# The second pair's third query product ahead of the third per-head scores, in place of behind the first transposes

## The chip, the cores and the metric

One Trainium2 chip. The program runs on eight cores, each of which computes 4 of the 32 batch elements; no core waits for another. The time is device microseconds of the slowest core. The engines of a core are TensorE (PE in the profile, its weight loads PEld), VectorE (DVE), ScalarE (ACT), GpSimd (POOL) and SyncE (SP), which issues the transfers.

## The reference

Two blocks of attention and feed-forward on `x` and `ctx_1024`, each (32, 128, 128) in float32. The case is about the second attention, with 16 heads of 64:

```python
x = x + xattn_top32(_layernorm(x), ctx)         # first attention, top 32 of the scores
x = x + ffn(_layernorm(x))                      # 64 small networks of 16 hidden units
xn = _layernorm(_layernorm(x), ln_gamma, ln_beta)
q = (xn @ w_q).reshape(B, SQ, 16, 64)           # the product that is moved is part of this
k, v = split(ctx @ w_kv)
attn = softmax(einsum('bqhd,bkhd->bhqk', q * 64**-0.5, k))
out = einsum('bhqk,bkhd->bqhd', attn, v).reshape(B, SQ, 1024)
x = x + (out @ w_out + b_out) * tanh(gate)
x = x + moe(_layernorm(x))                      # 8 experts of 512, the best 2 for each token
```

## The kernel before, in words

A core holds its four batch elements as `x` (128 x 512), and works on them in two pairs of 256 columns. Each engine has one program written out by hand, and the engines meet at semaphores alone; the order in which each engine's program lists its work is the order in which it is done.

**The query product.** The queries of the second attention, `qT`, are 8 chunks of 128 rows by 512 columns. `queries(d)` (first pair) and `queries_1(d)` (second pair) compute the chunks 2d and 2d + 1 for one pair, d from 0 to 3: six f16 matmuls of 256 columns each (high and low parts of weights and inputs), lines 558 to 562 and 576 to 580. The result goes to the PSUM bank `FILL[d % 2]`, bank 6 or 7. So each product waits for the copy of the product before the last: `queries_1(2)` waits for `q_copy1` at 1, `queries_1(3)` for `q_copy1` at 2. The copies of the second pair, `copy_q1(d)` at line 1225, are all VectorE's; of the first pair ScalarE has two and VectorE has two (line 1220).

**The heads.** The attention is cut into eight units n (batch element j, half g of the heads), each unit into two tiles u = 2n and 2n + 1 of 128 x 512. For a unit:

- `scores(n)` on TensorE, 16 f32 matmuls (line 597) into the banks 2(n % 2) and 2(n % 2) + 1. From n = 2 on it waits until the exponentials of the tiles that lie in these banks are done: `c_exp` at 2n - 2. `scores(2)` thus waits for tile 1. `scores(0)` to `scores(3)` need the first pair's queries alone; `scores(4)` is the first to need the second pair's.
- `maxima(u)` on VectorE (line 1201), `exps(u)` on ScalarE (line 927), `reciprocal(u)` on VectorE (line 1209), the normalising product on GpSimd (line 395, `c_norm`).
- `turn_p(u)` on TensorE, four f32 transposes (line 608) into bank 4 or 5, and `copy_p(u)` on VectorE (line 1216).
- `values(n)` on TensorE, 16 f32 matmuls (line 622) into bank 6. `values(0)` waits for `c_tc` at 2 (the copies of the first two transposes) and, since bank 6 is that of the query products, for `q_copy1` at 4: all four copies of the second pair's queries.
- `copy_o(n)` on ScalarE (line 937), and `project(n)` on TensorE (line 639) into bank 7.

VectorE's program around the change is, with no other instruction between:

```python
copy_q1(0); reciprocal(0); maxima(2); maxima(3); reciprocal(1); copy_q1(1)
maxima(4); copy_p(0); reciprocal(2); maxima(5); copy_q1(2)
copy_p(1); reciprocal(3); copy_q1(3)
copy_p(2); reciprocal(4); maxima(6); reciprocal(5); maxima(7); copy_p(3)
```

ScalarE does `exps(0)` to `exps(5)` one after another here, a weight conversion, and then `copy_o(0)`. GpSimd normalises tile after tile, with conversions of expert weights in between (lines 318 to 337). All loads that these instructions need have been issued by SyncE before; there is none in this stretch. After the attention come the experts (lines 645 to 647, 695 to 697), which take TensorE to the end.

Of the kernel before, what the change touches and what calls it, by code (L numbers as in the profile page):

```python
# [83 lines left out]
def build(nc, t, out):  # L84
    with ExitStack() as ctx:
# [6 lines left out]
        def blk(a, j, n=1):  # L92
            return a[:, P * j:P * (j + n)]
# [103 lines left out]
        def bank(b):  # L197
            return ps[:, b, :]

        def pair(a, p):  # L200
            return a[:, HALF * p:HALF * (p + 1)]
# [205 lines left out]
        def _(pe):  # L407
# [157 lines left out]
            def queries_1(d):  # L565

                if d == 0:
                    pe.wait_ge(q_copy, 2)
                    pe.wait_ge(xq_hi, 2)
                elif d == 1:  # L570
                    pe.wait_ge(q_copy0, 2)
                else:
                    pe.wait_ge(q_copy1, d - 1)
                for i in range(2):
                    dst, w = blk(bank(FILL[d % 2]), JP * i, JP), slice(P * (2 * d + i), P * (2 * d + i + 1))
                    pe.matmul(dst, wqhi[:, w], pair(xhi, 1), start=True, stop=False)
                    pe.matmul(dst, wqlo[:, w], pair(xhi, 1), start=False, stop=False)
                    if d == 0:
                        pe.wait_ge(xq_lo, 2)
                    ins = pe.matmul(dst, wqhi[:, w], pair(xlo, 1), start=False, stop=True)  # L580
                ins.then_inc(q_mm1, 1)

            def scores(n):
                j, g = divmod(n, 2)

                if n < 2:
                    pe.wait_ge(q_copy, n + 1)
                    pe.wait_ge(q_copy0, n + 1)
                elif n == 2 * JP:
                    pe.wait_ge(q_copy1, CH // 2)  # L590
                if n >= 2:

                    pe.wait_ge(c_exp, 2 * n - 2)
                for a in range(4):
                    for e in range(2):
                        r = slice(DH * e, DH * (e + 1))
                        ins = pe.matmul(blk(bank(2 * (n % 2) + e), a), qT[r, 4 * g + a, P * j:P * (j + 1)],  # L597
                                        kT[r, 4 * g + a, P * j:P * (j + 1)], start=True, stop=True)
                        if a == 3:
                            ins.then_inc(c_s, 1)  # L600

            def turn_p(u):

                pe.wait_ge(c_norm, u + 1)
                if u >= 2:
                    pe.wait_ge(c_tc, u - 1)
                for a in range(4):
                    ins = pe.transpose(blk(bank(PT[u % 2]), a), blk(pr[:, u % 4, :], a), ident)  # L608
                ins.then_inc(c_t, 1)
# [134 lines left out]
            queries_1(0)  # L744
            scores(1)
            queries_1(1)
            scores(2)
            turn_p(0)
            queries_1(2)
            turn_p(1)  # L750
            queries_1(3)
            for n in range(1, UNITS - 1):
# [763 lines left out]
```

## Time and profile before

| | |
|---|---|
| Median of 3 runs | 126.67 us (126.53 to 126.7) |
| The profiled execution | 126.75 us, its slowest core's span 125.0 us |
| Spans of the eight cores | 124.2 to 125.0 us |
| Busy share of the span | TensorE 94%, VectorE 81%, ScalarE 83%, GpSimd 50% |
| From 37 to 52 us | TensorE 14.28 of 15 us, VectorE 13.96, ScalarE 13.46, GpSimd 12.35 |

The rows are of core 7, the slowest. A TensorE instruction's duration covers its way through the array; how closely matmuls follow one another is read from their starts. In the timelines a row with xN holds N instructions that follow closely, and the bracket at its end is the engine's idle time ahead of it and what ended it. In the chain of waits each row is what the end waited for at that time.

### The profile page before, as it was taken

The numbers are of one execution on the slowest core, as the hardware profiler recorded it, in microseconds if no ns is written. First come the engines' busy times: TensorE is split into PE (matmuls) and PEld (weight loads), VectorE is DVE, ScalarE is ACT, GpSimd is POOL, SyncE is SP. The second block draws the span as 40 slices with busy tenths as digits, with TensorE's granted clock in tenths as the row PEclk, the third lists the DMA queues.
The fourth block names the chain that finished last, engine by engine and source line by source line (L and its number), as shares of the span: only waits on it lengthen the run. The fifth ranks groups of instructions, "written<-read, shape, count | busy, mean of one in ns | idle before, by whom it ended". The sixth has DMA issues, their size and how long they took to land.

```text
span 125.0 us, 3339 instructions; the slowest of 8 cores (124.2 to 125.0 us)
## 1 busy us (share of the span) xinstructions
PE 117.4 (94%) x1180; PEld 93.0 (74%) x1180; DVE 101.5 (81%) x303; ACT 103.4 (83%) x294; POOL 62.0 (50%) x84
## 2 busy tenths in 40 slices
PE   6997999889999999999999999999999999999992
PEld 2365634454358688788888788999999899999991
DVE  0866998389498989979889967999998998767782
ACT  4158977898869899958989986999999999999930
POOL 2026788799949849987899689502100000000000
PEclk9999999999999999999999999999999999999999
DMA  4996087999900000000000000000000000100001
GB/s 102 222 213 215 7 262 164 288 293 337 333 18 0 8 0 0 0 8 0 0 8 0 0 0 5 0 0 0 5 3 5 0 0 6 42 3 5 0 0 42
DMA packets 4564, 8.10 MB, mean 65 GB/s; under 512 B 636, under 2 KB 1476, under 8 KB 4548
## 3 DMA queue, kind: packets, MB, share of 16 engines
q1 hardware_dynamic: 4548, 7.90, 22.5%
q8 instruction: 9, 0.15, 0.5%
q14 instruction: 7, 0.06, 0.2%
HBM read 7.63 MB, written 0.26 MB: 63 GB/s over the span
## 4 chain that ended last, share of the span: by engine, by line
PE 67%; DVE 16%; ACT 8%; POOL 5%; issue 2%; DVEq 0%
PE ps L695 6%; PE ps L645 6%; PE ps L697 6%; PE ps L696 6%; PE ps L646 6%; PE ps L647 6%; PE ps L639 5%; PE ps L449 5%; PE ps L608 5%; PE ps L622 4%; PE ps L597 4%; ACT pr L927 3%; DVE work L1095 3%; DVE top L1085 3%; POOL pr L395 2%
## 5 line engine op out<-in xcount | busy, mean ns | idle before, releaser
L927 ACT ACTIVATE pr<-ps,nmax 128x128 f32<-128x128 f32 x64 | 22.6, 402 | 3.3 <-DVE nmax L1201 3.3
L395 POOL TENSOR_TENSOR pr<-pr,prec 128x512 f32<-128x512 f32 x16 | 16.6, 1041 | 5.5 <-DVE prec L1209 5.5
L645 PE MATMUL ps<-xhi,w1hi 128*128 128x256 f16 x64 | 17.5, 273 | 0.2 <-issue 0.2
L992 ACT ACTIVATE kT<-ps,cols_sb 128x256 f32<-128x256 f32 x44 | 17.2, 476 | 0.4 <-PE ps L647 0.2
L646 PE MATMUL ps<-xlo,w1hi 128*128 128x256 f16 x64 | 17.4, 273 | 0.0
L647 PE MATMUL ps<-xhi,w1lo 128*128 128x256 f16 x64 | 17.4, 273 | 0.0
L927 ACT ACTIVATION_READ_ACCUMULATOR pr<-ps,nmax 128x1 f32 x64 | 15.5, 242 | 0.0
L695 PE MATMUL ps<-w2hi,kT 128*128 128x128 f16 x88 | 15.3, 219 | 0.1
L697 PE MATMUL ps<-w2hi,kT 128*128 128x128 f16 x88 | 15.3, 219 | 0.0
L696 PE MATMUL ps<-w2lo,kT 128*128 128x128 f16 x88 | 15.3, 219 | 0.0
L1340 DVE TENSOR_TENSOR kT<-kT 128x1024 f16<-128x1024 f32 x10 | 12.2, 1221 | 2.9 <-ACT kT L1005 2.9
L1216 DVE COPY pts<-ps 128x512 f32<-128x512 f32 x16 | 11.0, 685 | 3.3 <-PE ps L608 3.2
L1005 ACT ACTIVATE kT<-kT 128x1024 f16<-128x1024 f32 x11 | 11.6, 1058 | 0.8
L1201 DVE TENSOR_REDUCE nmax<-ps 128x4 f32<-128x512 f32 x16 | 10.7, 673 | 0.4 <-PE ps L597 0.3
L608 PE MATMUL ps<-wa_sb,pr 128*128 128x128 f32 x64 | 10.2, 281 | 0.0
L597 PE MATMUL ps<-kT,qT 64*128 64x128 f32 x128 | 9.3, 284 | 0.5 <-ACT pr L927 0.3
L597 PEld LDWEIGHTS ps<-kT,qT 64*128 64x128 f32 x128 | 7.8, 187 | 2.2 <-issue 1.6
L639 PE MATMUL ps<-wo_sb,oT 128*128 128x128 f32 x64 | 8.9, 285 | 0.4 <-ACT oT L937 0.2
L1356 DVE SCALAR_TENSOR_TENSOR vA<-ps,gw,vA 128x128 f32<-128x128 f32 x28 | 8.6, 344 | 0.7 <-PE ps L697 0.7
L695 PEld LDWEIGHTS ps<-w2hi,kT 128*128 128x128 f16 x88 | 8.7, 99 | 0.3 <-issue 0.3
L622 PE MATMUL ps<-pts,vC 128*64 128x128 f32 x128 | 8.8, 279 | 0.0
L639 PEld LDWEIGHTS ps<-wo_sb,oT 128*128 128x128 f32 x64 | 7.7, 191 | 1.3 <-ACT oT L937 0.4
(188 smaller groups left out, 342.2 us busy)
## 6 DMA issues: line engine op xcount, KB each, us to landing
w1raw<-w SPq DMA_DIRECT2D x8, 256.0 KB, 8.5
w2raw<-w SPq DMA_DIRECT2D x8, 256.0 KB, 9.5
wk_sb<-wk SPq DMA_DIRECT2D x2, 256.0 KB, 5.9
wv_sb<-wv SPq DMA_DIRECT2D x1, 512.0 KB, 8.4
wq_sb<-wq SPq DMA_DIRECT2D x1, 512.0 KB, 4.2
wo_sb<-wo SPq DMA_DIRECT2D x1, 512.0 KB, 10.0
wa_sb<-wa SPq DMA_DIRECT2D x2, 192.0 KB, 5.5
rows_sb<-rows SPq DMA_DIRECT2D x1, 320.0 KB, 7.6
```

Of the source, the lines that this page charges most:

```text
L395: pool.tensor_tensor(pv, pv, prec[:, u % 4, :].unsqueeze(2).to_broadcast([P, 4, P]), ALU.mult).then_inc(c_norm, 1)
L597: ins = pe.matmul(blk(bank(2 * (n % 2) + e), a), qT[r, 4 * g + a, P * j:P * (j + 1)], kT[r, 4 * g + a, P * j:P * (j + 1)], start=True, sto ...
L608: ins = pe.transpose(blk(bank(PT[u % 2]), a), blk(pr[:, u % 4, :], a), ident)
L639: ins = pe.matmul(blk(bank(OUT), j % JP), oT[:, j % 2, c, :], wo[:, c, :], start=(c == 0), stop=(c == CH - 1))
L645: pe.matmul(dst, wh, ah, start=True, stop=False)
L646: pe.matmul(dst, wh, al, start=False, stop=False)
L647: return pe.matmul(dst, wl, ah, start=False, stop=True)
L695: pe.matmul(result(s, i), hh, w2hi[:, e, w], start=(c == 0), stop=False)
L696: pe.matmul(result(s, i), hh, w2lo[:, e, w], start=False, stop=False)
L697: ins = pe.matmul(result(s, i), hl, w2hi[:, e, w], start=False, stop=(c == HC - 1))
L927: ins = act.activation(blk(pr[:, u % 4, :], a), blk(bank(u % 4), a), ACT.Exp, scale=-1.0, bias=nmax[:, u % 4, a:a + 1], accum_out=psums[:, ...
L992: act.activation(hid[s % 3][:, c, :], bank(L1[c])[:, 0:HALF], ACT.Gelu, scale=1.0 / W1SCALE, bias=cols[:, C_MB1 + k:C_MB1 + k + 1]).then_i ...
```

## The change

One call in TensorE's program moves up by two places: `queries_1(2)` stood behind `scores(2)` and `turn_p(0)`, and stands ahead of both. Its six matmuls, their weight loads and its wait (`q_copy1` at 1) move together. Nothing else is different, on no engine.

```diff
             queries_1(0)
             scores(1)
             queries_1(1)
+            queries_1(2)
             scores(2)
             turn_p(0)
-            queries_1(2)
             turn_p(1)
             queries_1(3)
             for n in range(1, UNITS - 1):
```

## Rows read from the trace of the kernel before

**Rows 1.** The page: its head, and busy time by engine.

```profile
span 125.0 us, 3339 instructions; the slowest of 8 cores (124.2 to 125.0 us)
PE 117.4 (94%) x1180; PEld 93.0 (74%) x1180; DVE 101.5 (81%) x303; ACT 103.4 (83%) x294; POOL 62.0 (50%) x84
```

**Rows 2.** Chain of waits, 44 to 52 us: start, length, what.

```profile
44.10 1.16 PE ps L597 x16
...
49.27 1.08 PE ps L622 x16
...
50.38 0.70 ACT oT L937
...
51.12 1.16 PE ps L639 x8
```

**Rows 3.** Chain of waits, 58 to 67 us.

```profile
58.58 0.70 ACT oT L937
...
60.96 1.04 POOL pr L395
...
66.47 0.66 PE ps L608 x4
```

**Rows 4.** Timeline of TensorE's matmuls: start, length, line, operands, count.

```profile
41.87 1.16 PE L597 MATMUL ps<-kT,qT 64*128 64x128 f32 x16 [0.22 <-DVE qT L1220]
...
43.52 0.27 PE L580 MATMUL ps<-xlo,wqhi 128*128 128x256 f16 x1
...
44.10 1.16 PE L597 MATMUL ps<-kT,qT 64*128 64x128 f32 x16 [0.31 <-ACT pr L927]
...
45.19 0.66 PE L608 MATMUL ps<-wa_sb,pr 128*128 128x128 f32 x4
...
45.69 0.27 PE L576 MATMUL ps<-xhi,wqhi 128*128 128x256 f16 x1
...
46.34 0.60 PE L608 MATMUL ps<-wa_sb,pr 128*128 128x128 f32 x4
...
47.32 0.27 PE L580 MATMUL ps<-xlo,wqhi 128*128 128x256 f16 x1
...
47.52 1.16 PE L597 MATMUL ps<-kT,qT 64*128 64x128 f32 x16
...
48.62 0.65 PE L608 MATMUL ps<-wa_sb,pr 128*128 128x128 f32 x4
49.24 1.09 PE L622 MATMUL ps<-pts,vC 128*64 128x128 f32 x16
```

**Rows 5.** Timeline of VectorE.

```profile
41.04 0.68 DVE L1220 TENSOR_SCALAR qT<-ps 128x512 f32<-128x512 f32 x1
...
42.23 0.68 DVE L1225 TENSOR_SCALAR qT<-ps 128x512 f32<-128x512 f32 x1
...
44.32 0.66 DVE L1225 TENSOR_SCALAR qT<-ps 128x512 f32<-128x512 f32 x1
45.29 0.69 DVE L1201 TENSOR_REDUCE nmax<-ps 128x4 f32<-128x512 f32 x1 [0.31 <-PE ps L597]
...
48.44 0.66 DVE L1225 TENSOR_SCALAR qT<-ps 128x512 f32<-128x512 f32 x1
49.31 0.69 DVE L1216 COPY pts<-ps 128x512 f32<-128x512 f32 x1 [0.21 <-PE ps L608]
```

**Rows 6.** Timeline of TensorE's weight loads, at `scores(3)`.

```profile
47.52 0.97 PEld L597 LDWEIGHTS ps<-kT,qT 64*128 64x128 f32 x16 [0.21 <-issue]
```

**Rows 7.** Timeline of GpSimd: the second, third and fourth normalisation.

```profile
44.48 1.04 POOL L395 TENSOR_TENSOR pr<-pr,prec 128x512 f32<-128x512 f32 x1 [0.36 <-DVE prec L1209]
46.75 1.04 POOL L395 TENSOR_TENSOR pr<-pr,prec 128x512 f32<-128x512 f32 x1 [1.23 <-DVE prec L1209]
...
48.86 1.04 POOL L395 TENSOR_TENSOR pr<-pr,prec 128x512 f32<-128x512 f32 x1
```

**Rows 8.** Timeline of ScalarE: the end of the fourth exponentials.

```profile
46.54 0.29 ACT L927 ACTIVATION_READ_ACCUMULATOR pr<-ps,nmax 128x1 f32 x1
```

## The prediction

> **What bounds the kernel now.** I read the views from the outside in. First the page's head and its list of busy engines: TensorE is busy for 94% of the span, ScalarE for 83% and VectorE for 81% [rows 1]. An average over stages like that says only that TensorE is the likely setter of the end, so the next view is the chain of waits. The reader should look there at the stretch from 44.10 to 51.12 us, in which the moved product lies. The chain goes back-to-back along TensorE from the third per-head scores at 44.10 to the end of the first values at 50.35, then over ScalarE's scaled copy at 50.38 to the first projection at 51.12 [rows 2]. It goes on along TensorE to the copy at 58.58, crosses GpSimd from 60.96, and is back on TensorE at 66.47 [rows 3]. So what delays `values(0)` delays the end, as everything after it hangs on it; what makes TensorE's work before it shorter helps only if nothing else holds `values(0)`.
>
> That "if" is the question, and the chain can't answer it, since it names one predecessor for each step. So the third view is the timeline by engine. On TensorE the reader should see two things [rows 4]. Before `scores(2)` at 44.10 there is a hole: the last matmul of `queries_1(1)` starts at 43.52, and the scores wait for ScalarE's exponentials. After it there is no hole: transposes at 45.19, `queries_1(2)` at 45.69, transposes at 46.34, `queries_1(3)`, `scores(3)` at 47.52, transposes at 48.62, `values(0)` at 49.24. On VectorE [rows 5] there is a second, equally tight line: it idles 0.31 us for `scores(2)` to end, starts the row maxima of them at 45.29, and then runs eight instructions with no idle time between them, the last of which is `copy_q1(3)`, 48.44 to 49.10. `values(0)` waits for that copy (`q_copy1` at 4). How long does TensorE take to start after such a copy? The first pair's copy at 41.04 ends at 41.72 [rows 5], and the scores that wait for it start at 41.87 [rows 4]: 0.15 us. 49.10 + 0.15 = 49.25, and `values(0)` started at 49.24. So TensorE's queue and VectorE's queue arrive at `values(0)` together, within 0.01 to 0.04 us; both lines start at `scores(2)`.
>
> **The change part by part.** Nothing is added or removed: six f16 matmuls of 256 columns with their weight loads change their place on TensorE, with the wait for `q_copy1` at 1. No DMA, no instruction of another engine is moved.
>
> The wait first. `q_copy1` at 1 comes from the second pair's first copy on VectorE, 42.23 to 42.91 [rows 5], while the array isn't free for the product before 43.63 (below). The bank that the product writes, `FILL[0]`, is the one this copy reads, and nothing else uses it then. I cost the wait at nothing. If it weren't met, `scores(2)` would be queued behind it, and with it everything named below.
>
> The length of the product: it starts at 45.69 and the transposes behind it at 46.34 [rows 4], so 0.65 us for six, 0.11 each.
>
> The new place. `queries_1(1)` leaves the array free at 43.52 + 0.11 = 43.63. `scores(2)` may start at 44.10, so the hole is 0.47 us, and the product is 0.65 us long. It doesn't fit: it runs from 43.63 to 44.28, 0.18 us past the point at which the scores may start. To this comes the handover from an f16 product to the f32 scores. It is seen once with nothing to wait for: the last matmul of `queries_1(3)` starts at 47.32 and `scores(3)` at 47.52 [rows 4], 0.20 us in place of 0.11, so 0.09 more. Today this handover before `scores(2)` is hidden in the hole. `scores(2)` then starts at 44.28 + 0.09 = 44.37, 0.27 us late. From both sides: 0.18 if the handover costs nothing, 0.33 if the product behind a product also pays what a product behind transposes pays (45.69 - 45.19 = 0.50 for four transposes of 0.11, so 0.06). I take 0.27, the nearest row being the same two kinds of instruction in the same order.
>
> The trace shows that the weights of `scores(3)` begin to load at 47.52, with the matmul itself and after 0.21 us without a load [rows 6]. The Trainium skill, "TensorE: Matmul & The Clock Gate", section "Step-by-step: what each phase is for", says that the queue pulls a weight load ahead of matmuls in flight so that the next tile's weights load meanwhile. By that rule the handover would be hidden and `scores(2)` 0.18 us late, by the row 0.27 us.
>
> TensorE after that. `scores(2)` 44.37; `turn_p(0)` 1.09 later at 45.46; `turn_p(1)` follows directly, four transposes of 0.11 later at 45.90, since its normalised tile is ready at 44.48 + 1.04 = 45.52 [rows 7]; `queries_1(3)` 0.50 later at 46.40 (as 45.19 to 45.69); `scores(3)` 0.65 + 0.09 later at 47.14 (it needs the fourth exponentials, which end at 46.54 + 0.29 = 46.83 [rows 8]); `turn_p(2)` 1.10 later at 48.24. So TensorE is ready for `values(0)` at 48.86, 0.38 us before today's 49.24: that is 0.65 for the product taken out of the line, less 0.27.
>
> VectorE after that. Its order is unchanged, and its line starts with `scores(2)`. Every instruction from 45.29 on shifts by 0.27: `maxima(4)` to 45.56, `copy_q1(3)` to 48.71 to 49.37. Earlier query products and transposes can't help it, as it has no idle time between the two. `values(0)` then starts at 49.37 + 0.15 = 49.52, by the shift at 49.51: 0.27 us later than today, with TensorE idle for 0.65 us in front of it. The gain of 0.38 is turned into this idle time.
>
> Who is late next: GpSimd's third normalisation, at 46.75 behind VectorE's reciprocal, shifts to 47.02 and ends at 48.06, still ahead of `turn_p(2)` at 48.24; its fourth, at 48.86, to 49.13 [rows 7], which ends at 50.17, ahead of `turn_p(3)` at about 50.54. `copy_p(2)` at 49.31 had idled 0.21 us [rows 5]: VectorE is free for it at 49.31 again, so this slack takes the shift and the maxima behind it don't move. But the main line doesn't go over them: `values(0)` +0.27, ScalarE's copy at 50.38 +0.27, `project(0)` at 51.12 +0.27 [rows 2], and from there on contiguously [rows 3].
>
> The sum: +0.27 us, nothing to set against it. The profiled execution took 126.75 us, 125.0 of it span; 126.75 + 0.27 = 127.02. The median of the runs shown is 126.67, 0.08 lower, so I expect 126.94 there. In per cent this is 0.21, right at the bound of 0.2% (0.25 us) below which a measurement of this kernel tells nothing.
>
> **The rivals.**
>
> *Faster: the hole is filled and TensorE's time is kept.* TensorE is the busiest engine, the chain lies on it, and 0.47 us of its waiting is put to use. If `values(0)` followed its own queue, all behind it would come 0.38 us earlier: 126.67 - 0.38 = 126.29. For it speaks the chain, which shows TensorE alone [rows 2]. Against it speak the copy's end at 49.10 and the 0.15 us [rows 4, 5]. It decides at the slack of VectorE's line in front of `values(0)`: with more than 0.27 us of it the change pays, and I read 0.00 to 0.04.
>
> *The delay is taken up.* +0.27 at `values(0)`, but it is lost again at one of the crossings between engines before 66.47 [rows 3], if GpSimd or ScalarE there hangs on something that did not shift. That gives 126.67. Against it: ScalarE's copy, the exponentials, the reciprocal and GpSimd's products follow one another there with each waiting for the one before, and the head of them is a TensorE instruction that shifts.
>
> *The handover is free.* Weights are loaded behind the moved product's last matmuls, `scores(2)` is 0.18 late: 126.85, within 0.2%. The one row there is speaks against it [rows 4, 6]; the hole today hides what it would show. The rule of the Trainium skill named above would give this case.
>
> *The delay grows.* The shifted VectorE and GpSimd instructions come to lie differently beside each other, or the two queues miss each other once more (the fourth normalisation has only 0.37 us before `turn_p(3)`), and the product costs up to its whole length: 126.67 + 0.65 = 127.32. I see no row in which it happens, as the order is kept and most things shift alike.
>
> **How the numbers follow.** The forecast case, +0.27 with bounds 0.18 to 0.33, gets 0.52, and its own range is 126.85 to 127.00; the handover for nothing 0.10 (126.85); taken up 0.15 (126.67); faster 0.12 (126.29); grown 0.11 (127.05 to 127.32). The forecast case lies across the bound of 126.92: I give 0.37 of it to slower and 0.15 to the same. So slower 0.37 + 0.11 = 0.48, same 0.15 + 0.10 + 0.15 = 0.40, faster 0.12. The range goes from 126.5, below the case in which nothing changes by a little of the faster one, to 127.2, which takes in half of the grown one; what it leaves out is the 0.12 and half of the 0.11, some 0.17.
>
> **What the profile of the changed kernel would show.** The idle time of TensorE in front of `scores(2)` gone, and those scores 0.18 to 0.33 us later, counted from the last matmul of `queries_1(1)` (today 0.58 us after it, then about 0.85). VectorE idle for about 0.6 us rather than 0.31 before `maxima(4)`, and without idle time from there to the end of `copy_q1(3)` and on through `copy_p(2)`. `turn_p(1)`, `queries_1(3)` and `scores(3)` about 0.4 us earlier than today. A new idle time of about 0.65 us on TensorE before `values(0)`, released by VectorE's copy into `qT`. The distance from `values(0)` to the end unchanged. The prediction is wrong if `values(0)` starts earlier than today (VectorE's line was not binding), if it starts later but the end doesn't move (taken up), or if `scores(2)` isn't late.

## The result and the profile after

The changed kernel takes 127.06 us against 126.79 us for the kernel before (medians of 24 runs each), a ratio of 1.0024 with a 95% interval of 1.0015 to 1.0033: 0.24% or 0.30 us slower. Now and then an execution falls into a slower state of the chip (one of the 24 of the kernel before took 141.65 us, one of the 12 of the first experiment below 141.89), and the ratios and what is worked out from them leave such executions out. The profiled execution's slowest core spans 125.3 us (125.0 before), with a granted TensorE clock of 1.0 on every core.

Everything up to the second per-head scores runs as before, 0.05 us earlier in this execution. To compare, I count from the start of `scores(1)`: 41.87 before [rows 4], 41.82 after.

TensorE's matmuls after the change (start, length, line, operands, count, idle time ahead of it with its releaser):

```profile
41.82 1.16 PE L597 MATMUL ps<-kT,qT 64*128 64x128 f32 x16 [0.22 <-DVE qT L1220]
...
43.47 0.27 PE L580 MATMUL ps<-xlo,wqhi 128*128 128x256 f16 x1
...
43.58 0.27 PE L576 MATMUL ps<-xhi,wqhi 128*128 128x256 f16 x1
...
44.13 0.27 PE L580 MATMUL ps<-xlo,wqhi 128*128 128x256 f16 x1
...
44.33 1.16 PE L597 MATMUL ps<-kT,qT 64*128 64x128 f32 x16
...
45.42 1.09 PE L608 MATMUL ps<-wa_sb,pr 128*128 128x128 f32 x8
...
46.35 0.27 PE L576 MATMUL ps<-xhi,wqhi 128*128 128x256 f16 x1
...
47.10 1.16 PE L597 MATMUL ps<-kT,qT 64*128 64x128 f32 x16
...
48.19 0.65 PE L608 MATMUL ps<-wa_sb,pr 128*128 128x128 f32 x4
...
49.47 1.09 PE L622 MATMUL ps<-pts,vC 128*64 128x128 f32 x16 [0.63 <-DVE qT L1225]
```

The reader should see the moved product directly behind the one before it (43.58 after 43.47) and `scores(2)` directly behind the product, with no wait: 44.33, which is 2.51 us after `scores(1)` where it was 2.23 [rows 4]. The two groups of transposes are one row of eight, as no product parts them. `scores(3)` comes 5.28 after `scores(1)`, where it came 5.65 after it: TensorE's queue is 0.37 us shorter. And in the last row that time is gone: `values(0)` waits 0.63 us, for VectorE's copy into `qT`, and starts 7.65 after `scores(1)` in place of 7.37. All eight cores agree: 7.65 or 7.66 us after the change, behind 0.62 or 0.63 of idle time, and 7.37 to 7.39 before.

VectorE after the change:

```profile
44.28 0.66 DVE L1225 TENSOR_SCALAR qT<-ps 128x512 f32<-128x512 f32 x1
45.52 0.69 DVE L1201 TENSOR_REDUCE nmax<-ps 128x4 f32<-128x512 f32 x1 [0.59 <-PE ps L597]
...
48.67 0.66 DVE L1225 TENSOR_SCALAR qT<-ps 128x512 f32<-128x512 f32 x1
49.25 0.68 DVE L1216 COPY pts<-ps 128x512 f32<-128x512 f32 x1
```

Its idle time in front of `maxima(4)` is 0.59 us where it was 0.31 [rows 5], and from 45.52 on there is none, through `copy_q1(3)` (48.67 to 49.33) and `copy_p(2)`, which had idled 0.21 us. 49.33 + 0.14 is the start of `values(0)`.

The chain of waits names the new line. Before, it went along TensorE from 44.10 [rows 2]; after:

```profile
44.40 1.14 PE ps L597 x16
45.54 0.61 DVE nmax L1201
...
47.47 0.60 DVE qT L1225
48.07 0.60 DVE pts L1216
...
48.75 0.59 DVE qT L1225
49.34 0.14 issue
49.47 1.11 PE ps L622 x16
...
50.61 0.70 ACT oT L937
...
51.34 1.16 PE ps L639 x8
...
58.81 0.71 ACT oT L937
...
66.72 0.66 PE ps L608 x4
```

From the copy behind `values(0)` on, the rows that answer to rows of before are 0.22 to 0.26 us later (50.61 for 50.38, 51.34 for 51.12, 58.81 for 58.58, 66.72 for 66.47 [rows 2, 3]), and 0.05 us more counted from `scores(1)`. Nothing takes the delay up.

### The profile page after: what moved, and what is told of

Its sections match the earlier page's. It is cut to its first block, busy times and chain, and to the rows that moved or that the text cites. A ratio compares the mean times of both kernels' runs of the same rounds, so it can differ in the third digit from the quotient of the medians.

```text
span 125.3 us, 3339 instructions; the slowest of 8 cores (124.4 to 125.3 us)
## 1 busy us (share of the span) xinstructions
PE 117.3 (94%) x1180; PEld 92.9 (74%) x1180; DVE 101.5 (81%) x303; ACT 103.5 (83%) x294; POOL 62.0 (49%) x84
## 4 chain that ended last, share of the span: by engine, by line
PE 65%; DVE 19%; ACT 6%; POOL 5%; issue 3%; DVEq 0%
PE ps L695 6%; PE ps L645 6%; PE ps L697 6%; PE ps L696 6%; PE ps L646 6%; PE ps L647 6%; PE ps L639 5%; PE ps L449 5%; PE ps L622 4%; PE ps L597 4%; PE ps L608 3%; DVE work L1095 3%; DVE top L1085 3%; POOL pr L395 2%; DVE ps L1135 2%
```

## The experiments

Seven kernels: a group of four and a group of three, each group timed beside the kernel before on one chip (medians of before 126.6 and 126.69 us). All but the one that computes the product twice keep the work as it is and change its order alone. Times below "from `scores(1)`" are differences of starts in the timeline of the slowest core of each profiled execution.

### The copy of the moved product goes along

```diff
--- after.py
             reciprocal(1)
             copy_q1(1)
+            copy_q1(2)
             maxima(4)
             copy_p(0)
             reciprocal(2)
             maxima(5)
-            copy_q1(2)
             copy_p(1)
```

> The changed kernel, and on VectorE the copy of the moved product, copy_q1(2), ahead of maxima(4) in place of behind maxima(5). VectorE theory (the line from the third scores over VectorE to values(0) sets it): VectorE stands idle for 0.59 us ahead of maxima(4) in the changed kernel, the moved product is finished by then, so the copy of 0.60 us fits into the idle time and copy_q1(3) ends 0.60 earlier. values(0) then starts at about 48.85 us, limited by TensorE's own queue, 0.6 us earlier than in the changed kernel and 0.4 earlier than in the kernel before. Of this, ScalarE's weight conversion (its end at 50.13 holds the copy behind values(0)) lets through about 0.48 at the first projection, 0.25 against the kernel before: 0.2% faster than before, 0.4% faster than the changed kernel. Rival (the delay is the late third scores alone, through ScalarE's exponentials or GpSimd): no change against the changed kernel, 0.2% slower than before.

Measured: ratio 0.9992 (0.9982 to 1.0003), 126.57 us. VectorE's part went as expected:

```profile
44.01 1.26 DVE L1225 TENSOR_SCALAR qT<-ps 128x512 f32<-128x512 f32 x2
45.25 0.69 DVE L1201 TENSOR_REDUCE nmax<-ps 128x4 f32<-128x512 f32 x1
...
47.80 0.66 DVE L1225 TENSOR_SCALAR qT<-ps 128x512 f32<-128x512 f32 x1
...
54.33 1.34 DVE L1194 TENSOR_SCALAR w2hi<-w2raw 128x512 f16<-128x512 f32 x1
55.60 0.68 DVE L1201 TENSOR_REDUCE nmax<-ps 128x4 f32<-128x512 f32 x1
```

Both copies run one behind the other, and `maxima(4)` follows without idle time. With `scores(1)` at 41.55 and `values(0)` at 48.61, the distance is 7.06 us: 0.59 less than in the changed kernel, 0.31 less than before. So VectorE's line did set `values(0)`, and the delay of the change is gone: the rival falls. It still sets it here, by a little, where TensorE's queue had been expected to: the last copy's end and the release give 47.80 + 0.66 + 0.15 = 48.61. The expected 0.2% against the kernel before did not come, though. At `project(0)`, 0.32 us of the gain was still there (8.93 against 9.25 from `scores(1)`, expected 0.25); at `maxima(8)`, in the last row above, 0.04 (14.05 against 14.09, 55.96 - 41.87). Just before it lies VectorE's weight conversion, which took 1.34 us here and 1.07 in the kernel before. It ran beside a conversion of GpSimd's. GpSimd's timeline of the same execution:

```profile
46.70 1.04 POOL L395 TENSOR_TENSOR pr<-pr,prec 128x512 f32<-128x512 f32 x1 [1.49 <-DVE prec L1209]
47.70 1.16 POOL L334 TENSOR_TENSOR w1lo<-w1raw,w1hi 128x512 f16<-128x512 f32 x1
48.82 3.04 POOL L395 TENSOR_TENSOR pr<-pr,prec 128x512 f32<-128x512 f32 x3
51.82 1.46 POOL L352 TENSOR_TENSOR x_res<-x_res,boC 128x512 f32<-128x512 f32 x1
53.24 1.04 POOL L395 TENSOR_TENSOR pr<-pr,prec 128x512 f32<-128x512 f32 x1
54.24 1.15 POOL L337 TENSOR_TENSOR w2lo<-w2raw,w2hi 128x512 f16<-128x512 f32 x1
```

The last of them in the kernel before:

```profile
54.60 1.15 POOL L337 TENSOR_TENSOR w2lo<-w2raw,w2hi 128x512 f16<-128x512 f32 x1
```

GpSimd has no idle time from 46.70 on. Its third normalisation starts 5.15 us after `scores(1)`, later than in the kernel before (46.75 - 41.87 = 4.88), and its conversion 12.69 after it, 0.04 earlier than before (12.73): the same 0.04 as at `maxima(8)`. Once TensorE and VectorE are faster here, GpSimd is the next to set the pace, and its line hangs on `reciprocal(2)`.

### Half of the product in the hole

```diff
--- before.py
-            def queries_1(d):
+            def queries_1(d, halves=(0, 1)):
 ...
-                for i in range(2):
+                for i in halves:
 ...
-                ins.then_inc(q_mm1, 1)
+                if 1 in halves:
+                    ins.then_inc(q_mm1, 1)
 ...
             queries_1(1)
+            queries_1(2, (0,))
             scores(2)
             turn_p(0)
-            queries_1(2)
+            queries_1(2, (1,))
```

> The kernel before with three of the product's six matmuls in the hole ahead of the third scores and three left at the old place. Three take 0.33 us and the handover 0.09, together 0.42, and the hole is 0.47: the scores start when they did, 0.58 us after the last matmul of queries_1(1). VectorE theory: VectorE's line is untouched, so values(0) starts when it did and the time is the same as before (within 0.1%), though TensorE's queue is 0.33 us shorter. Rival (TensorE's queue is what sets values(0)): 0.33 us faster, 0.26%.

Measured: ratio 0.9999 (0.9989 to 1.0009). The first and the last of these rows carry the verdict:

```profile
43.88 1.16 PE L598 MATMUL ps<-kT,qT 64*128 64x128 f32 x16
...
46.98 1.16 PE L598 MATMUL ps<-kT,qT 64*128 64x128 f32 x16
...
49.02 1.09 PE L623 MATMUL ps<-pts,vC 128*64 128x128 f32 x16 [0.30 <-DVE qT L1227]
```

With `scores(1)` at 41.64, `scores(2)` is at 2.24 (before 2.23), `scores(3)` at 5.34 (before 5.65), and `values(0)` at 7.38 (before 7.37), behind 0.30 us of idle time. TensorE's queue is 0.31 us shorter and nothing comes of it. What half the product doesn't do is to delay the scores, and then there is no loss either.

### The product twice

```diff
--- before.py
-            def queries_1(d):
+            def queries_1(d, marked=True):
 ...
-                ins.then_inc(q_mm1, 1)
+                if marked:
+                    ins.then_inc(q_mm1, 1)
 ...
             queries_1(1)
+            queries_1(2, marked=False)
             scores(2)
```

> The kernel before with the product computed twice: an extra time in the hole ahead of the third scores, and at its old place as well. It has the delay of the change without its shortening of TensorE's queue. VectorE theory: the third scores are 0.27 us late, and so is values(0); the same time as the changed kernel, 0.2% slower than before, since taking the product out of the queue behind the scores was worth nothing. Rival (the shortening is worth something): slower than the changed kernel by up to 0.65 us, 0.5%.

Measured: ratio 1.0014 (1.0004 to 1.0024). With `scores(1)` at 41.87, TensorE shows:

```profile
44.38 1.16 PE L598 MATMUL ps<-kT,qT 64*128 64x128 f32 x16
...
47.81 1.16 PE L598 MATMUL ps<-kT,qT 64*128 64x128 f32 x16
```

`scores(2)` is at 2.51, as in the changed kernel, and `scores(3)` at 5.94 where the changed kernel has it at 5.28. `values(0)` starts at 49.52, 7.65 from `scores(1)`: exactly as in the changed kernel, though TensorE had 0.65 us more to do. The two lines end together again here, as in the kernel before: TensorE's queue alone, with the 1.72 us that lay between `scores(3)` and `values(0)` there (49.24 - 47.52), would give 5.94 + 1.72 = 7.66. The centre lies 0.1% under the changed kernel's, within the intervals; the rival's 0.5% is excluded.

### The copy ahead with the product at its old place

The first experiment's edit to VectorE's program, made to the kernel before.

> The kernel before with the VectorE edit alone: copy_q1(2) ahead of maxima(4), the product at its old place. The product ends at about 46.50 us there, so VectorE waits for it from 44.98, the maxima of the third scores start at about 47.13 rather than 45.29, and values(0) at about 50.49, 1.25 us late. VectorE theory: 1.0% slower than before, so neither edit alone gives a gain. Rival (VectorE's order is free): same as before.

Measured: ratio 1.0112 (1.0096 to 1.0129). VectorE waits:

```profile
46.46 0.69 DVE L1225 TENSOR_SCALAR qT<-ps 128x512 f32<-128x512 f32 x1 [1.57 <-PE ps L580]
```

`values(0)` starts 8.63 us after `scores(1)`, 1.26 later than before (expected 1.25). VectorE's conversion takes 1.34 us here too, and `maxima(8)` is 1.53 late (57.40 - 41.78 = 15.62, before 14.09). Each of the two edits alone is a loss; only together do they fill both engines' idle time.

### The third reciprocal ahead of the first copy

The first experiment's kernel, with one more exchange:

```diff
             maxima(4)
-            copy_p(0)
             reciprocal(2)
+            copy_p(0)
             maxima(5)
```

> The changed kernel with the copy of the moved product ahead of maxima(4), and besides reciprocal(2) ahead of copy_p(0). In the run with the copy ahead alone, values(0) came 0.31 us earlier than in the kernel before (counted from the second scores), but the maxima of the fifth scores only 0.04: GpSimd ran without a pause from its third normalisation to its conversion of w2lo, and VectorE's conversion of w2hi beside that took 1.34 us in place of 1.07. Theory (GpSimd's queue gave the gain back): the third normalisation starts with its reciprocal, 0.6 us earlier, GpSimd's line behind it comes about 0.35 us earlier, and the time falls by about 0.3 us more: 0.3% faster than before. Rival (VectorE's own queue up to the conversion gave it back): the same as with the copy ahead alone, 0.1% faster than before.

Measured: ratio 0.9966 (0.9954 to 0.9979), 126.28 us. GpSimd and VectorE, in this order:

```profile
46.31 1.04 POOL L395 TENSOR_TENSOR pr<-pr,prec 128x512 f32<-128x512 f32 x1 [0.90 <-DVE prec L1209]
...
49.68 2.04 POOL L395 TENSOR_TENSOR pr<-pr,prec 128x512 f32<-128x512 f32 x2 [0.20 <-DVE prec L1209]
...
54.18 1.16 POOL L337 TENSOR_TENSOR w2lo<-w2raw,w2hi 128x512 f16<-128x512 f32 x1
```

```profile
54.55 1.08 DVE L1194 TENSOR_SCALAR w2hi<-w2raw 128x512 f16<-128x512 f32 x1
55.55 0.68 DVE L1201 TENSOR_REDUCE nmax<-ps 128x4 f32<-128x512 f32 x1
```

With `scores(1)` at 41.76, the normalisation starts 4.55 after it (5.15 with the copy ahead alone), GpSimd has idle time again, and `maxima(8)` comes at 13.79, 0.30 ahead of the kernel before. GpSimd's conversion is ahead by as much (54.18 - 41.76 = 12.42, before 12.73). The gain is kept from here on: at the transposes of the last norm (line 413) it is 0.29. GpSimd's queue was what had given it back.

### The conversion out of the way as well

The kernel of the last experiment, and besides, in VectorE's loop:

```diff
                     maxima(7)
+                if n == 2:
+                    upper_w2(4)
                 copy_p(2 * n + 1)
                 if n == 1:
                     upper_w1(4)
-                elif n == 2:
-                    upper_w2(4)
                 elif n == 3:
```

> As the run before, and besides VectorE's conversion w2hi of expert 4 moved from behind copy_p(5) to ahead of it, where VectorE stands idle for 0.83 us. It then no longer lies ahead of the maxima of the fifth scores. Theory (this conversion, drawn out beside GpSimd's, is where the gain was lost): these maxima follow their scores at once, up to 0.8 us earlier, ScalarE's exponentials with them; at ScalarE's copy of the third values about 0.6 us is left; 0.5% faster than before. Rival: the conversion beside GpSimd's addition takes as long there and holds copy_p(5) up; 0.3% faster than before or less.

Measured: ratio 0.9951 (0.9937 to 0.9964), 126.13 us, the fastest version of the study.

```profile
53.06 0.41 DVE L1194 TENSOR_SCALAR w2hi<-w2raw 128x512 f16<-128x512 f32 x1
53.98 0.69 DVE L1216 COPY pts<-ps 128x512 f32<-128x512 f32 x1 [0.51 <-PE ps L608]
55.06 0.69 DVE L1201 TENSOR_REDUCE nmax<-ps 128x4 f32<-128x512 f32 x1 [0.39 <-PE ps L597]
```

The conversion takes 0.41 us in its new place, and `maxima(8)` waits for its scores again: 13.26 after `scores(1)` at 41.80, 0.83 ahead of the kernel before. ScalarE's third `copy_o` is 0.81 ahead (57.70), more than expected. From `project(0)`, itself 0.32 ahead, to 69 us the chain then runs along TensorE alone without a gap, so that later no more than TensorE allows is kept: the transposes of the last norm (line 413, 70.74) are 0.43 ahead. The ratio gives 0.62 us (0.46 to 0.80); where the rest of it comes from isn't shown.

### The two VectorE edits without the move

The kernel before, with `reciprocal(2)` ahead of `copy_p(0)` and the conversion ahead of `copy_p(5)`.

> The kernel before, with its product and the copy of it at their old places, and the two VectorE edits of the run before alone: reciprocal(2) ahead of copy_p(0), and w2hi of expert 4 ahead of copy_p(5). Theory: values(0) starts when it does in the kernel before; the conversion's new place gains at the fifth scores' maxima, and what is left at the third values is limited by TensorE's contiguous queue, so little: 0.0 to 0.1% faster than before, while the version with the product and its copy moved keeps its 0.3 to 0.5%. Rival (the place of the product plays no part in the best version): the same time as that version.

Measured: ratio 0.9986 (0.9976 to 0.9996), 126.56 us: 0.14% faster, where 0.0 to 0.1% was expected, and its interval takes that in. `values(0)` is at 7.39 from `scores(1)` (49.16 - 41.77), as before; `maxima(8)` comes at 13.59, 0.50 ahead; the transposes at line 413 are 0.11 ahead (71.03), since TensorE's line from 44 us on is what it was. The intervals of this version and the last do not meet: the place of the product, with its copy, is worth about 0.35% there. The move that cost 0.24% by itself is a gain once VectorE and GpSimd follow.

## Why the prediction was right

**The product doesn't fit the hole** (step: 0.18 us over, 0.09 for the handover). Shown. `scores(2)` starts 0.86 us after the start of the last matmul of `queries_1(1)` (44.33 - 43.47), forecast 0.85; it is 0.28 later from `scores(1)`, forecast 0.27. The handover is 0.20 us in both places of the changed kernel (44.13 to 44.33; and `scores(3)` at 47.10 is 46.35 + 5 x 0.11 + 0.20). The weights of `scores(2)` load with the matmul, as those of `scores(3)` did before [rows 6]:

```profile
44.33 0.97 PEld L597 LDWEIGHTS ps<-kT,qT 64*128 64x128 f32 x16 [0.21 <-issue]
```

With half the product the hole is large enough and the scores are not late.

**The wait for `q_copy1` costs nothing.** Shown: 43.47 to 43.58 is the distance of two neighbours within a product.

**VectorE's line sets `values(0)`, TensorE's shorter queue is worth nothing.** Shown from three sides: half the product takes 0.31 us out of the queue at no change of time, the product twice puts 0.65 us back at no later `values(0)` (there the two lines end together), and relieving VectorE of one copy of 0.60 us on this line brings it 0.59 forward. The idle time forecast before it was 0.65, measured 0.63.

**Slack that takes the shift without effect.** `copy_p(2)` has no idle time any more and GpSimd's third normalisation waits for VectorE 1.50 us in place of 1.23, as forecast. GpSimd's fourth ends at 49.09 + 1.04 = 50.13, 0.37 us ahead of its transposes at 50.50, the distance that the prediction had:

```profile
46.98 1.04 POOL L395 TENSOR_TENSOR pr<-pr,prec 128x512 f32<-128x512 f32 x1 [1.50 <-DVE prec L1209]
...
49.09 3.04 POOL L395 TENSOR_TENSOR pr<-pr,prec 128x512 f32<-128x512 f32 x3
```


**The delay reaches the end.** Shown: the chain carries it through all crossings. VectorE's last instruction starts 73.32 us after `values(0)` before and 73.37 after (122.56 - 49.24 and 122.84 - 49.47). The forecast was +0.27, the medians differ by 0.27 and the ratio gives 0.30 us (0.19 to 0.42). The absolute time was forecast at 126.94 and is 127.06; the kernel before itself took 126.79 in these runs, where the forecast had started from 126.67. That the size came out to a few hundredths is closer than the prediction's own bounds for this case, 0.18 to 0.33, had promised, and it had given the case 0.52 only; so much of the agreement is luck, and the mechanism is not.

**The rivals.** *Faster* needed more than 0.27 us of slack in VectorE's line. The read of 0.00 to 0.04 was right, and the experiment that makes the slack shows the 0.3 us appear at `values(0)`. *Taken up* did not happen in the change, yet its mechanism exists in the same kernel: in the first experiment a gain of 0.32 us was taken up 5 us further on by a conversion beside GpSimd's. It worked there against a gain, since GpSimd's line had not moved with the rest; the change's delay moved GpSimd's line too. The prediction's reason, that all engines shift alike, held for the delay and did not hold for the gain of the first experiment. *The handover is free* is excluded by the 0.20 us.

The miss of the study is an expectation: 0.2% for the copy ahead, measured 0.08% (-0.03% to 0.18%). The step that failed was that what has reached `project(0)` reaches the end.

## What to carry to other kernels

When an engine's queue is full behind a hole, ask what else arrives at the next join at the same time: here the chain of waits named TensorE, while VectorE's eight instructions from the same starting point ended 0.14 us, one release, before the same matmul. A product moved into idle time helps only if what consumes it moves too, and it must fit, its handover included; 0.65 + 0.09 us in a hole of 0.47 delays all that hangs on the instruction behind it. A gain in one engine's order was kept here only as far as the next engine whose line hadn't moved with it.

## What the runs showed of the hardware that was not expected

VectorE's conversion of a 128 x 512 tile from float32 to float16 in SBUF took between 0.41 and 1.34 us for the same work. What is the same in these rows is where it ends. In the kernel with the copy ahead it ran from 54.33 to 55.67, beside GpSimd's conversion from 54.24 to 55.39; with the third reciprocal ahead from 54.55 to 55.63, beside 54.18 to 55.34. In both it ends 0.28 or 0.29 us after GpSimd's, however early it began, as if the greater part of it had waited. It need not be a conversion of GpSimd's. In the kernel before, another of VectorE's conversions ends at 52.48, 0.28 us after two normalisations of GpSimd's (52.20):

```profile
51.84 0.64 DVE L1190 TENSOR_SCALAR w1hi<-w1raw 128x512 f16<-128x512 f32 x1
```

```profile
50.16 2.04 POOL L395 TENSOR_TENSOR pr<-pr,prec 128x512 f32<-128x512 f32 x2 [0.26 <-DVE prec L1209]
```

And the one that took 0.41 us, from 53.06 to 53.47, began as GpSimd's addition was ending, 0.29 us after whose end it ends too:

```profile
51.72 1.46 POOL L352 TENSOR_TENSOR x_res<-x_res,boC 128x512 f32<-128x512 f32 x1
```

By this reading it was short in its new place because it began only 0.12 us before GpSimd's instruction was over. On cores 1, 4, 6 and 7 of all nine kernels, every one of these conversions from 50 to 64 us begins within an instruction of GpSimd's on 128 x 512 and ends 0.27 to 0.30 us after it. One at 67.77 in the kernel before began while GpSimd was at a small instruction on 128 x 2 (67.36 to 68.23), took 0.42 us and ended first: that one was not held up, and why isn't shown. The Trainium skill, "SBUF — State Buffer", section "SBUF: two separate sides", says that a VectorE operation in a two-port mode and a GpSimd operation take a shared pair of ports by an exclusive lock, so that the later one waits for the whole of the earlier; these rows agree, up to the 0.13 or 0.14 us by which the conversion ends earlier than a full wait and 0.42 us would give. So an early start of such a conversion next to GpSimd's work bought nothing here, and in a row it shows as a long duration, not as idle time.

A weight load of the per-head scores behind the products' f16 matmuls starts with its matmul, 0.20 us after the last one, in each of these rows (47.52 [rows 6] and 44.33); transposes follow the same product after 0.11 (46.23 to 46.34 in the kernel before). The two differ in more than one thing (half the array's rows, pairs of matmuls for two heads), and which of them costs the 0.09 us was not tried.
